# A two-layer decoder on one core: the recurrence's outputs summed by accumulating transposes, and a new table of lane turns

## The chip, the cores and the metric

The kernel runs on one core of one Trainium2 chip. The time is device microseconds of one execution, as the median of several. The program is one launch; its engines run instruction streams of their own and meet only at semaphores.

## The reference, cut to what matters

Four sequences of 512 positions with 128 features go through six sublayers, each added to its input and normalised: a long convolution (hyena), a masked attention over 77 context rows, a feed-forward net with quantised weights, a selective recurrence, an attention with 16 heads over the same context, and a net that picks experts by product keys. All is float32. The change lies in the recurrence:

```python
    u, res = (x_and_res[..., :d_inner], x_and_res[..., d_inner:])
    u = jax.nn.silu(u)
    delta = jax.nn.softplus(u @ W_delta + b_delta)
    Bm = u @ W_B
    Cm = u @ W_C
    A = -jnp.exp(A_log)

    def step(h, inp):
        d_t, B_t, C_t, u_t = inp
        dA = jnp.exp(d_t[..., None] * A)
        h = dA * h + d_t[..., None] * B_t[:, None, :] * u_t[..., None]
        y_t = jnp.einsum('bdn,bn->bd', h, C_t)
        return (h, y_t)
    ...
    y = jnp.swapaxes(ys, 0, 1) + u * D_param
    y = y * jax.nn.silu(res)
    return y @ W_out
```

Here d_inner is 256 and n runs over 16 states. y is the sum over the 16 states of h times C.

## The kernel before

**Lanes and passes.** The four sequences are done in two passes of two. The two sequences of a pass are lanes 0 and 1. Each lane has half of PSUM (four banks of 512 columns, `PS[s]`) and an arena of its own in SBUF (`mem[s]`), whose pieces are reused from sublayer to sublayer. Lane 0's arena also holds `key_pick`, which both lanes read in the experts.

**The order.** Each engine has one program, written as a generator per lane. A generator yields between turns: a turn is a few instructions of one lane with their waits. `in_turn` (line 604) merges the two generators by a table, `LANE_RUNS` (line 576): for each engine a list of numbers, the first the number of turns of lane 0, the next of lane 1, then lane 0 again, and so on. The order on every engine is thus fixed ahead, and an engine that waits for one lane holds up the other lane's turns behind it. The numbers that the yields give (clock and stage) are not used by `in_turn`.

**Sublayers.** A lane's turns run through hyena, cross0 (masked attention) and bitffn, with `memory` (keys and values of the second attention) merged in; I call these four the front. Then come scan (the recurrence, with folded_keys merged in on TensorE and ScalarE), cross1 (the second attention) and experts.

**The recurrence.** The scan runs along time on VectorE, for 256 channels as two halves of 128 partitions. ScalarE makes dA for each state by two exponentials (line 1205) and delta times u times B with time on the partitions, four instructions (line 1217). TensorE turns that product into banks 2 and 3 by eight transposes (line 863). VectorE scans over both halves at once (line 1551), reading banks 2 and 3; so the transposes of the next state wait for the scan of this one. GpSimd multiplies the states by C (line 1789), with C of the state spread over the partitions by a DMA that SyncE issues (line 685, two buffers, so the load for state n + 2 waits for the product of state n). TensorE sums the products over the states in banks 0 and 1 with plain matmuls against the identity, two of 512 columns for a state (line 870). The semaphore `y_acc` counts these sums; GpSimd waits for it before it writes a product buffer again. At the end VectorE adds u times D and multiplies by the gate (lines 1557 and 1561), and TensorE applies W_out (line 877).

**The second attention.** The products with a_q (line 945) are squared (line 1260) and summed (line 1591) for the norms. Then eight sets of eight heads follow one another: scores (line 958), maxima (lines 1602 and 1604), eight exponentials with their sums (line 1272), weights turned (line 971, copied at 1614) and multiplied with the values (line 981). Banks 0 and 1 hold the scores of one set.

**The experts.** For each of 4 blocks of 128 positions and 8 heads, 1024 sums of two key scores are made by TensorE and ScalarE (line 1029), by ScalarE alone (line 1316) or by VectorE (line 1712), cut at a threshold on VectorE (line 1729) and added up over the heads, turned, by accumulating transposes on TensorE (line 1076). VectorE multiplies the sums by the experts' values (line 1698), TensorE makes the outputs (line 1048). Best keys and thresholds come from VectorE (lines 1663 to 1689). A residual and its normalisation (lines 1380, 1363, 1366, 1368, GpSimd's 1769, and 1375, which makes the new x) end each sublayer. The two convolutions of hyena start at lines 1400 and 1403.

Of the kernel before, what the change touches and what calls it, by code (L numbers as in the profile page):

```python
# [26 lines left out]
P = 128  # L27
# [45 lines left out]
def decoder(nc, x, ctx_1024, mask_BxSxS2_ik1, L0_attn_w_in, L0_attn_b_in, L0_attn_w_conv,  # L73
# [43 lines left out]
    with ExitStack() as ctx:  # L117
# [108 lines left out]
        def per_lane(**sizes):  # L226
            made = [carve(mem[s], sizes) for s in range(LANES)]
            return [[m[name] for m in made] for name in sizes]
# [28 lines left out]
        _, AT, MX, NM, SM, RD = per_lane(  # L257
            front=(P, (6 * DJ * S,), F32), at=(P, (3, 4, P), F32), mx=(P, (8,), F32), nm=(P, (8,), F32),
            sm=(P, (2, 8), F32), rd=(P, (2, 8), F32))
        _, KW = per_lane(front=(P, (10 * DJ * S,), F32), kw=(P, (H, C), F32))  # L260
        _, QSQ = per_lane(front=(P, (3 * DJ * S,), F32), qsq=(P, (2, H, E), F32))

# [28 lines left out]


        TURNS = dict(
            x_loaded=16, ctx_loaded=16, mask_loaded=16, stored=16, x_ready=6, turned=14, xT_ready=8,
            u_ready=6, conv0=2, v1_ready=1, y_ready=1, v3_ready=1, o_ready=4, var_ready=14, rstd_ready=14,
            s_ready=9, l_ready=9, p_ready=9, pT_ready=1, q_ready=5, qT_ready=5, h_ready=4, hpre_ready=4,
            g_ready=8, silu_u=2, silu_r=2, d_ready=2, bc_ready=2, delta_ready=2, bc_sb=2,
            bc_out=16, C_even=128, C_odd=128, dA_ready=16, dz_ready=16, dbu_done=16, scan_done=16,
            hc_done=16, y_acc=16, yg_ready=1, k_ready=5, ksq_ready=2, kn_ready=1, kT_ready=1, v_ready=3,
            v_sb=3, qsq_ready=4, xr_ready=1, sim_ready=4, sim_sb=4, wh_ready=32, wh_used=32, z_ready=8,  # L300
            g_sb=8, hw_ready=4, pair_full=18, pair_free=18, aq_ready=4, own_done=26, pn_ready=8, wT_ready=12,
            asum_ready=6, softplus_step=4, kvar_ready=1, krstd_ready=1, m_sb=2, ssq_done=4,
# [262 lines left out]
        for s in range(LANES):  # L565
            for k in range(NB):
# [7 lines left out]
        MEM = dict(k=14.5, kT=32.0, v=(36.5, 38.5, 42.5), stage=4.5)  # L574

        LANE_RUNS = dict(
            sync=("1 1 4 4 5 1 1 1 1 2 1 1 2 1 1 2 2 2 1 4 2 1 1 1 4 4 5 3 2 1 2 1 1 1 1 3 2 1 1 4 1 1 1"),
            tensor=("1 2 2 1 3 1 1 3 3 1 1 1 4 6 5 5 5 1 1 1 1 2 1 1 1 2 1 2 7 1 2 1 2 2 2 3 1 1 1 2 3 1 1 "
# [7 lines left out]
            scalar=("2 2 2 2 3 3 3 1 1 1 3 5 5 3 3 2 1 1 1 1 4 2 6 1 1 4 2 1 2 4 4 1 3 3 2 2 1 4 2 2 4 2 2 "  # L586
# [5 lines left out]
            vector=("3 3 3 1 1 2 2 1 1 3 2 1 2 1 1 2 3 1 2 2 3 2 1 1 1 1 1 3 5 2 1 5 3 1 2 1 1 1 1 2 1 1 2 "  # L592
# [7 lines left out]
            gpsimd=("2 2 2 1 1 2 1 1 1 1 5 1 1 1 1 2 1 1 2 1 1 2 2 2 2 2 1 3 1 1 1 1 3 1 3 2 2 1 1 2 1 1 1 "  # L600
                "2 1 1 1 4 1 1 2 2 2 1 1 2 1 1 1 1 5 3 2 1 2 1 1 1 1 3 2 1 1 1 1 1 1 2 1 2 1 1 2 1 1 2 "
                "2 1 1 2 2 1 1 2 1 1 1 1 1 1 1 3 1"))

        def in_turn(program, lane_runs):

# [103 lines left out]
        def pe_program(block):  # L709
            @block.tensor  # L710
            def _(pe):
                w = Signals(pe)

                def G(n, s):
                    return sg[n][s]
# [99 lines left out]
                def scan(s, b):  # L815
# [37 lines left out]
                    for n in range(NS + 1):  # L853
                        if n < NS:
                            yield (3.7, 4.0)[s] + n
                            w.next(G("dz_ready", s))
                            if n == 0:
                                w.next(G("xT_ready", s))
                            else:
                                w.next(G("scan_done", s))  # L860
                            for j in range(DJ):
                                for k in range(NB):
                                    mm = pe.transpose(ps[:, 2 + j, k * P:(k + 1) * P],  # L863
                                                      DZ[s][:, n % 2, k, j * P:(j + 1) * P], ident[:])
                            mm.then_inc(G("dbu_done", s), 1)
                        if n >= 1:
                            yield (4.2, 4.8)[s] + n
                            w.next(G("hc_done", s))
                            for j in range(DJ):
                                mm = pe.matmul(ps[:, j, :], ident[:], HC[s][:, (n - 1) % 2, j, :],  # L870
                                               start=(n == 1), stop=(n == NS), skip_group_check=True)
                            mm.then_inc(G("y_acc", s), 1)
                    yield 6 + NS
                    w.next(G("yg_ready", s))
                    for k in range(NB):
# [126 lines left out]
                def experts(s, b):  # L1002
# [17 lines left out]
                    def key_sums(k, h):  # L1020

                        pair("sum", k, h)
                        if k == 0:
                            w.reach(G("sim_sb", s), NB)
                            if s == 0 and h == 0:
                                pe.wait_ge(p_toe, 48 + 16 * b)
                        rows = slice(h % 2 * 2 * NK, (h % 2 + 1) * 2 * NK)
                        for half in range(2):
# [69 lines left out]
        def act_program(block):  # L1098
            @block.scalar
            def _(act):  # L1100
# [63 lines left out]
                def scan(s, b):  # L1164
# [32 lines left out]
                    for n in range(NS):  # L1197
# [18 lines left out]
                        for k in range(NB):  # L1216
                            ins = nc.scalar.activation(DZ[s][:, n % 2, k, :], DUT[s][:, k, :], ACT.Identity,  # L1217
                                                       scale=BT[s][:, k, n:n + 1])
                        ins.then_inc(G("dz_ready", s), 1)

                def memory(s, b):
                    ps = PS[s]
# [129 lines left out]
        def dve_program(block):  # L1352
            @block.vector
            def _(dve):
# [155 lines left out]
                def scan(s, b):  # L1510
# [41 lines left out]
                                                     dA[s][:, n % 2].rearrange(flat), dbu.rearrange(flat), 0.0,  # L1552
                                                     ALU.mult, ALU.add).then_inc(G("scan_done", s), 1)
                    yield 5 + NS
                    w.next(G("y_acc", s), NS)
                    for j in range(DJ):
                        ins = nc.vector.scalar_tensor_tensor(out=TU[s][:, j, :], in0=UU[s][:, j, :],
                                                             scalar=m_D[:, j:j + 1], in1=ps[:, j, :],
# [290 lines left out]
```

## Time and profile before

| | us |
|---|---|
| median of three runs | 1086.77 (1086.48 to 1087.21) |
| the profiled execution | 1088.1 |
| span of its instructions | 1086.3 |
| TensorE busy | 826.3 |
| VectorE busy | 792.0 |
| ScalarE busy | 685.0 |
| GpSimd busy | 300.2 |

In the profile PE is TensorE's matmuls and PEld its weight loads, DVE is VectorE, ACT is ScalarE, POOL is GpSimd and SP is SyncE. Busy time is a sum over the whole span; a window shows the same for a stretch. PEclk is the clock that TensorE was granted, as a share of full speed (2.4 GHz); half of it is 1.2 GHz. A plain float32 matmul stands as two records, a transpose as one. The mean granted clock over the span is 0.883.

### The profile page before, as it was taken

The numbers are of one execution on the slowest core, as the hardware profiler recorded it, in microseconds if no ns is written. First come the engines' busy times: TensorE is split into PE (matmuls) and PEld (weight loads), VectorE is DVE, ScalarE is ACT, GpSimd is POOL, SyncE is SP. The second block draws the span as 40 slices with busy tenths as digits, with TensorE's granted clock in tenths as the row PEclk, the third lists the DMA queues.
The fourth block names the chain that finished last, engine by engine and source line by source line (L and its number), as shares of the span: only waits on it lengthen the run. The fifth ranks groups of instructions, "written<-read, shape, count | busy, mean of one in ns | idle before, by whom it ended". The sixth has DMA issues, their size and how long they took to land.

```text
span 1086.3 us, 13053 instructions
## 1 busy us (share of the span) xinstructions
PE 826.3 (76%) x4184; PEld 555.8 (51%) x4184; DVE 792.0 (73%) x1651; ACT 685.0 (63%) x2029; POOL 300.2 (28%) x175
## 2 busy tenths in 40 slices
PE   1667377889878699898876638678888879988982
PEld 1556144555546545666664524345554664565662
DVE  1188865767855559998987984567766666999994
ACT  1421558998368666956832254889836967887660
POOL 3021102678446410000012210258743740000000
PEclk9877578999989899989897858799999989989897
DMA  9200001222100000000000000122210000000000
GB/s 239 61 1 0 1 22 41 78 88 68 40 0 2 0 1 1 1 18 18 1 11 11 1 0 22 48 61 88 72 46 1 1 1 0 1 1 1 1 1 20
DMA packets 27246, 29.00 MB, mean 27 GB/s; under 512 B 7220, under 2 KB 17194, under 8 KB 27178
## 3 DMA queue, kind: packets, MB, share of 16 engines
q1 hardware_dynamic: 25208, 26.20, 8.3%
q10 hardware_dynamic: 1970, 1.97, 0.7%
q8 instruction: 33, 0.54, 0.2%
q14 instruction: 35, 0.29, 0.1%
HBM read 26.33 MB, written 1.84 MB: 26 GB/s over the span
## 4 chain that ended last, share of the span: by engine, by line
DVE 37%; PE 27%; ACT 13%; POOL 8%; issue 7%; DMA 2%; POOLq 0%; SPq 0%; DVEq 0%; ACTq 0%
DVE mem L1729 10%; POOL mem L1789 7%; ACT mem L1272 6%; DVE mem L1712 5%; DVE mem L1551 3%; ACT mem L1316 2%; PE ps L870 2%; PE ps L1076 2%; PE ps L958 2%; PE ps L906 2%; PE ps L1029 2%; PE ps L863 2%; DVE mem L1698 2%; DVE mem L1663 1%; PE ps L1040 1%
## 5 line engine op out<-in xcount | busy, mean ns | idle before, releaser
L1769 POOL TENSOR_TENSOR rs<-ve,minus_half 128x4 f32<-128x4 f32 (+1 forms) x56 | 89.8, 1604 | 586.2 <-DVE ve L1368 514.1
L1551 DVE TENSOR_TENSOR_SCAN mem<-mem,ps 128x1024 f32<-128x1024 f32 x64 | 144.6, 2279 | 66.9 <-PE ps L863 65.8
L1789 POOL TENSOR_TENSOR mem<-mem 128x1024 f32<-128x1024 f32 x64 | 151.5, 2377 | 127.9 <-DVE mem L1551 123.8
L1316 ACT ACTIVATE mem<-mem 128x32 f32<-128x32 f32 x768 | 166.9, 310 | 5.7 <-PE ps L1076 5.7
L1729 DVE SCALAR_TENSOR_TENSOR mem<-mem 128x1024 f32<-128x1024 f32 x128 | 160.2, 1277 | 12.1 <-ACT mem L1316 11.1
L1076 PE MATMUL ps<-ident,mem 128*128 128x128 f32 x1024 | 143.0, 293 | 30.9 <-DVE mem L1729 29.3
L1107 ACT ACTIVATE mem<-ps 128x512 f32<-128x512 f32 (+6 forms) x120 | 87.8, 742 | 116.2 <-PE ps L1029 44.9
L1076 PEld LDWEIGHTS ps<-ident,mem 128*128 128x128 f32 x1024 | 122.7, 151 | 69.8 <-DVE mem L1729 47.9
L870 PE MATMUL ps<-mem,ident 128*128 128x512 f32 x256 | 127.1, 631 | 16.2 <-POOL mem L1789 16.1
L1272 ACT ACTIVATE mem<-ps,mem,rs 128x77 f32<-128x77 f32 x256 | 102.3, 442 | 27.9 <-DVE mem L1604 27.8
L1217 ACT ACTIVATE mem<-mem 128x256 f32<-128x256 f32 x256 | 107.0, 494 | 0.1
L1205 ACT ACTIVATE mem<-mem,m_A 128x511 f32<-128x511 f32 x128 | 83.8, 710 | 29.9 <-DVE mem L1551 28.8
L863 PEld LDWEIGHTS ps<-ident,mem 128*128 128x128 f32 x512 | 60.7, 148 | 54.7 <-issue 41.4
L863 PE MATMUL ps<-ident,mem 128*128 128x128 f32 x512 | 69.4, 285 | 25.1 <-DVE mem L1551 16.9
L1029 PE MATMUL ps<-mem 64*128 64x512 f32 x160 | 81.0, 627 | 6.3 <-ACT mem L1107 6.1
L870 PEld LDWEIGHTS ps<-mem,ident 128*128 128x128 f32 x256 | 46.8, 198 | 62.8 <-issue 39.9
L1712 DVE TENSOR_TENSOR mem<-mem 128x1024 f32<-128x1024 f32 x64 | 77.2, 1216 | 0.0
L1272 ACT ACTIVATION_READ_ACCUMULATOR mem<-ps,mem,rs 128x1 f32 x256 | 59.0, 231 | 0.0
L958 PE MATMUL ps<-mem,xT 128*128 128x308 f32 x128 | 44.2, 473 | 18.9 <-ACT mem L1272 18.2
L1800 POOL TENSOR_TENSOR mem<-mem 128x616 f32<-128x616 f32 x32 | 39.0, 1217 | 55.6 <-DVE mem L1623 55.5
L1029 PEld LDWEIGHTS ps<-mem 64*128 64x128 f32 x160 | 27.3, 190 | 37.5 <-issue 28.1
L981 PE MATMUL ps<-vw,mem 128*128 128x128 f32 (+1 forms) x320 | 45.3, 283 | 0.0
(229 smaller groups left out, 1291.2 us busy)
## 6 DMA issues: line engine op xcount, KB each, us to landing
mem<-bc_rows SPq DMA_DIRECT2D x64, 256.0 KB, 3.2
mem<-in_x_dram SPq DMA_DIRECT2D x4, 256.0 KB, 3.3
mem<-key_rows SPq DMA_DIRECT2D x2, 512.0 KB
out_dram<-x SPq DMA_DIRECT2D x4, 256.0 KB, 2.3
mem<-in_mask_BxSxS_ik_dram SPq DMA_DIRECT2D x4, 154.0 KB, 3.8
mem<-n_L_ffn_expert_down_dram SPq DMA_DIRECT2D x1, 512.0 KB
mem<-in_L_xattn_Wo_dram SPq DMA_DIRECT2D x1, 512.0 KB
mem<-in_L_xattn_Wv_dram ACTq DMA_DIRECT2D x1, 512.0 KB
```

Source lines behind the costliest of these rows:

```text
L863: mm = pe.transpose(ps[:, 2 + j, k * P:(k + 1) * P], DZ[s][:, n % 2, k, j * P:(j + 1) * P], ident[:])
L870: mm = pe.matmul(ps[:, j, :], ident[:], HC[s][:, (n - 1) % 2, j, :], start=(n == 1), stop=(n == NS), skip_group_check=True)
L1029: mm = pe.matmul(ps[:, 2 + half, :], SIMT[s][rows, k % 2, h // 2, :], key_pick[rows, half * (NK // 2):(half + 1) * (NK // 2), :] .rearrang ...
L1076: mm = pe.matmul(ps[:, e // 4, (e % 4) * P:(e % 4 + 1) * P], WH[s][:, (k * PH + h) % WB, e * P:(e + 1) * P], ident[:], start=(h == 0 and e ...
L1217: ins = nc.scalar.activation(DZ[s][:, n % 2, k, :], DUT[s][:, k, :], ACT.Identity, scale=BT[s][:, k, n:n + 1])
L1272: ins = nc.scalar.activation(SC[s][:, k % 2, h, :], ps[:, i // 4, i % 4 * C:(i % 4 + 1) * C], ACT.Exp, scale=RS[s][:, k * H + h:k * H + h ...
L1316: ins = nc.scalar.activation(WH[s][:, n % WB, i * NK:(i + 1) * NK], sims[:, 1, h, :], ACT.Identity, bias=sims[:, 0, h, i:i + 1])
L1551: nc.vector.tensor_tensor_scan((HS, TU)[n % 2][s][:].rearrange(flat), dA[s][:, n % 2].rearrange(flat), dbu.rearrange(flat), 0.0, ALU.mult, ...
L1712: summed[n] = own(nc.vector.tensor_tensor(WH[s][:, n % WB, :].rearrange("p (i j) -> p i j", i=NK), spread(views(k)[:, 0, h, :], 2, NK), sp ...
L1729: nc.vector.scalar_tensor_tensor(out=wh, in0=wh, scalar=TH[s][:, k % 2, h:h + 1], in1=wh, op0=ALU.is_ge, op1=ALU.mult).then_inc(G("wh_read ...
L1769: nc.gpsimd.tensor_tensor(RS[s][0:rows, i * n:(i + 1) * n], VE[s][0:rows, i * n:(i + 1) * n], minus_half[0:rows, 0:n], ALU.pow)\
L1789: nc.gpsimd.tensor_tensor(HC[s][:, n % 2], (HS, TU)[n % 2][s][:], spread(CQ[s][:, n % 2, :], 1, DJ), ALU.mult)\
```

## The change

Four things are changed.

The sum over states on TensorE is made turned: instead of two matmuls of 512 columns with the identity as weights, eight transposes of 128x128 blocks accumulate the product's turned blocks in banks 0 and 1, with the positions on the partitions.

At the end ScalarE copies the turned sum (128x1024) into a new piece of the arena, `yT`, and TensorE turns it back with eight transposes into banks 0 and 1; VectorE's end of the recurrence waits for these. That is one more turn on ScalarE and one on TensorE for each lane and pass.

In the experts, TensorE's wait for `key_pick` stands in both lanes' programs, where only lane 0's had it.

The table of lane runs is new for every engine.

```diff
+        _, YT = per_lane(front=(P, (10 * DJ * S,), F32), yT=(P, (NB, DI), F32))
...
-            x_loaded=16, ctx_loaded=16, mask_loaded=16, stored=16, x_ready=6, turned=14, xT_ready=8,
+            x_loaded=16, ctx_loaded=16, mask_loaded=16, stored=16, x_ready=6, turned=14, xT_ready=9,
...
-            hc_done=16, y_acc=16, yg_ready=1, k_ready=5, ksq_ready=2, kn_ready=1, kT_ready=1, v_ready=3,
+            hc_done=16, y_acc=17, yg_ready=1, k_ready=5, ksq_ready=2, kn_ready=1, kT_ready=1, v_ready=3,
...
-            sync=("1 1 4 4 5 1 1 1 1 2 1 1 2 1 1 2 2 2 1 4 2 1 1 1 4 4 5 3 2 1 2 1 1 1 1 3 2 1 1 4 1 1 1"),
+            sync=("1 1 4 4 14 1 1 13 2 1 4 1 15 18 1 1"),
...
+            tensor=("3 3 3 1 1 3 3 1 1 1 3 1 1 5 5 5 3 2 1 1 1 2 2 1 2 3 33 1 1 1 1 1 1 1 2 2 1 1 2 2 1 2 "
...
+                "3 2 4 2 3 1 48"),
+            scalar=("4 4 3 3 3 1 1 1 2 1 1 4 3 1 2 4 3 2 1 2 5 1 4 4 1 2 1 3 33 2 1 6 1 2 2 2 1 2 3 3 1 2 "
...
+                "1 3 1 2 1 6 1 2 1 3 1 11 1 1 3 3 13 1 38"),
+            vector=("3 2 1 1 2 2 1 1 3 4 2 1 2 1 1 2 2 1 2 4 2 1 2 2 1 2 1 1 1 1 5 5 17 1 1 1 1 1 1 2 2 1 "
...
+                "2 1 2 2 1 1 1 2 1 7 1 3 2 3 1 1 1 1 1 4 1 1 1 3 2 1 1 1 1 1 59"),
+            gpsimd=("2 2 2 1 1 2 1 1 1 1 16 1 1 3 1 3 2 1 1 1 2 2 1 1 2 2 1 1 1 1 2 1 1 14 8 1 3 1 1 1 4 1 "
+                "1 1 1 1 6 1 1 1 4 1 2 2 1 2 2 1 1 2 2 3 1 2 1 18 1 1"))
...
                             w.next(G("hc_done", s))
-                            for j in range(DJ):
-                                mm = pe.matmul(ps[:, j, :], ident[:], HC[s][:, (n - 1) % 2, j, :],
-                                               start=(n == 1), stop=(n == NS), skip_group_check=True)
+                            for k in range(NB):
+                                for j in range(DJ):
+                                    at = k % 2 * DI + j * P
+                                    mm = pe.matmul(ps[:, k // 2, at:at + P],
+                                                   HC[s][:, (n - 1) % 2, j, k * P:(k + 1) * P], ident[:],
+                                                   start=(n == 1 and at == 0), stop=(n == NS and at == 3 * P),
+                                                   is_transpose=True, skip_group_check=True)
                             mm.then_inc(G("y_acc", s), 1)
+                    yield 4.9 + NS
+                    w.next(G("xT_ready", s))
+                    for j in range(DJ):
+                        for k in range(NB):
+                            mm = pe.transpose(ps[:, j, k * P:(k + 1) * P], YT[s][:, k, j * P:(j + 1) * P], ident[:])
+                    mm.then_inc(G("y_acc", s), 1)
...
-                            if s == 0 and h == 0:
+                            if h == 0:
                                 pe.wait_ge(p_toe, 48 + 16 * b)
...
+                    yield 4.85 + NS
+                    w.next(G("y_acc", s), NS)
+                    copy(YT[s][:].rearrange("p (a b) c -> p a (b c)", a=2), ps[:, 0:2, :], G("xT_ready", s))
...
-                    w.next(G("y_acc", s), NS)
+                    w.next(G("y_acc", s), NS + 1)
```

## Rows read from the trace of the kernel before

**Rows 1.** The page: busy us of each engine, and the loads of C.

```profile
PE 826.3 (76%) x4184; PEld 555.8 (51%) x4184; DVE 792.0 (73%) x1651; ACT 685.0 (63%) x2029; POOL 300.2 (28%) x175
...
mem<-bc_rows SPq DMA_DIRECT2D x64, 256.0 KB, 3.2
```

**Rows 2.** Windows by stage: length, busy us (x instructions) by engine, clock, DMA.

```profile
core 0: us, PE busy (x) PEld busy (x) DVE busy (x) ACT busy (x) POOL busy (x), PEclk, DMA share, GB/s
173.00:286.00 113.00, 94.91 (x430) 56.02 (x428) 84.79 (x52) 92.30 (x187) 77.21 (x33) 0.95 0.23 71
286.00:396.00 110.00, 87.75 (x428) 59.08 (x429) 63.72 (x177) 70.80 (x281) 46.33 (x28) 0.91 0.02 6
396.00:552.00 156.00, 136.31 (x739) 95.63 (x738) 143.80 (x317) 114.17 (x432) 1.97 (x1) 0.92 0.03 7
562.00:689.00 127.00, 80.70 (x410) 55.72 (x410) 92.03 (x253) 56.29 (x97) 19.84 (x15) 0.74 0.04 12
```

**Rows 3.** Groups by line: busy us, mean ns of one, idle before and its releasers.

```profile
L1076 PE MATMUL ps<-ident,mem 128*128 128x128 f32 x1024 | 143.0, 293 | 30.9 <-DVE mem L1729 29.3 <-ACT mem L1325 0.8
L870 PE MATMUL ps<-mem,ident 128*128 128x512 f32 x256 | 127.1, 631 | 16.2 <-POOL mem L1789 16.1
...
L1260 ACT ACTIVATE mem<-ps 128x1024 f32<-128x1024 f32 x16 | 16.1, 1034 | 14.5 <-PE ps L945 14.5
```

**Rows 4.** The chain that ended last, first pass: start us, us, what.

```profile
235.62 2.37 POOL mem L1789
...
238.03 1.98 PE ps L870 x4
...
254.83 2.56 ACT mem L1205 x4
257.39 3.20 ACT mem L1217 x8
...
301.84 3.30 ACT mem L1272 x16
```

**Rows 5.** Timeline, first scans of the first pass: start us, us, engine, line, idle before.

```profile
172.13 1.07 PE L863 MATMUL ps<-ident,mem 128*128 128x128 f32 x8
...
173.35 2.27 DVE L1551 TENSOR_TENSOR_SCAN mem<-mem,ps 128x1024 f32<-128x1024 f32 x1
...
177.36 2.29 DVE L1551 TENSOR_TENSOR_SCAN mem<-mem,ps 128x1024 f32<-128x1024 f32 x1 [1.74 <-PE ps L863]
```

**Rows 6.** Timeline, first scans of the second pass.

```profile
687.62 1.97 PE L863 MATMUL ps<-ident,mem 128*128 128x128 f32 x8 [3.31 <-ACT mem L1217]
689.63 2.29 DVE L1551 TENSOR_TENSOR_SCAN mem<-mem,ps 128x1024 f32<-128x1024 f32 x1 [6.47 <-PE ps L863]
...
692.06 1.94 PE L863 MATMUL ps<-ident,mem 128*128 128x128 f32 x8 [2.47 <-DVE mem L1551]
...
694.41 3.78 PE L870 MATMUL ps<-mem,ident 128*128 128x512 f32 x4 [0.41 <-POOL mem L1789]
...
697.99 1.26 PE L863 MATMUL ps<-ident,mem 128*128 128x128 f32 x8
```

**Rows 7.** Timeline of DVE where the first pass ends, both lanes.

```profile
548.53 1.21 DVE L1698 TENSOR_TENSOR mem<-ps,mem 128x1024 f32<-128x1024 f32 x1
...
557.48 1.11 DVE L1375 TENSOR_SCALAR x<-r,mv,rs 128x128 f32<-128x128 f32 x4 [0.90 <-POOL rs L1769]
...
568.58 1.12 DVE L1375 TENSOR_SCALAR x<-r,mv,rs 128x128 f32<-128x128 f32 x4 [1.12 <-POOL rs L1769]
```

**Rows 8.** Timeline of DVE: lane 0's x and its first head, both passes.

```profile
367.86 1.11 DVE L1375 TENSOR_SCALAR x<-r,mv,rs 128x128 f32<-128x128 f32 x4
...
396.28 1.28 DVE L1729 SCALAR_TENSOR_TENSOR mem<-mem 128x1024 f32<-128x1024 f32 x1
...
891.45 2.00 DVE L1375 TENSOR_SCALAR x<-r,mv,rs 128x128 f32<-128x128 f32 x4 [1.02 <-POOL rs L1769]
...
910.04 1.28 DVE L1729 SCALAR_TENSOR_TENSOR mem<-mem 128x1024 f32<-128x1024 f32 x1
```

**Rows 9.** The chain that ended last: the last head, from which the end follows.

```profile
1061.34 1.27 DVE mem L1729
```

More of the change, by code:

```diff
@@ L576, in decoder @@
         LANE_RUNS = dict(
-            sync=("1 1 4 4 5 1 1 1 1 2 1 1 2 1 1 2 2 2 1 4 2 1 1 1 4 4 5 3 2 1 2 1 1 1 1 3 2 1 1 4 1 1 1"),
-            tensor=("1 2 2 1 3 1 1 3 3 1 1 1 4 6 5 5 5 1 1 1 1 2 1 1 1 2 1 2 7 1 2 1 2 2 2 3 1 1 1 2 3 1 1 "
[7 rows of a table removed]
-            scalar=("2 2 2 2 3 3 3 1 1 1 3 5 5 3 3 2 1 1 1 1 4 2 6 1 1 4 2 1 2 4 4 1 3 3 2 2 1 4 2 2 4 2 2 "
[5 rows of a table removed]
-            vector=("3 3 3 1 1 2 2 1 1 3 2 1 2 1 1 2 3 1 2 2 3 2 1 1 1 1 1 3 5 2 1 5 3 1 2 1 1 1 1 2 1 1 2 "
[7 rows of a table removed]
-            gpsimd=("2 2 2 1 1 2 1 1 1 1 5 1 1 1 1 2 1 1 2 1 1 2 2 2 2 2 1 3 1 1 1 1 3 1 3 2 2 1 1 2 1 1 1 "
-                "2 1 1 1 4 1 1 2 2 2 1 1 2 1 1 1 1 5 3 2 1 2 1 1 1 1 3 2 1 1 1 1 1 1 2 1 2 1 1 2 1 1 2 "
-                "2 1 1 2 2 1 1 2 1 1 1 1 1 1 1 3 1"))
+            sync=("1 1 4 4 14 1 1 13 2 1 4 1 15 18 1 1"),
+            tensor=("3 3 3 1 1 3 3 1 1 1 3 1 1 5 5 5 3 2 1 1 1 2 2 1 2 3 33 1 1 1 1 1 1 1 2 2 1 1 2 2 1 2 "
[6 rows of a table added]
+            scalar=("4 4 3 3 3 1 1 1 2 1 1 4 3 1 2 4 3 2 1 2 5 1 4 4 1 2 1 3 33 2 1 6 1 2 2 2 1 2 3 3 1 2 "
[4 rows of a table added]
+            vector=("3 2 1 1 2 2 1 1 3 4 2 1 2 1 1 2 2 1 2 4 2 1 2 2 1 2 1 1 1 1 5 5 17 1 1 1 1 1 1 2 2 1 "
[6 rows of a table added]
+            gpsimd=("2 2 2 1 1 2 1 1 1 1 16 1 1 3 1 3 2 1 1 1 2 2 1 1 2 2 1 1 1 1 2 1 1 14 8 1 3 1 1 1 4 1 "
+                "1 1 1 1 6 1 1 1 4 1 2 2 1 2 2 1 1 2 2 3 1 2 1 18 1 1"))
         def in_turn(program, lane_runs):
```

32 rows, old and new, of tables (scalar, tensor, vector) are left out of this document.

## The prediction

> **What bounds the kernel now.** I read the page's busy shares first [rows 1]: no engine is over 76% of the span, so no single engine sets the time and the stages have to be read apart. The windows by stage do that [rows 2]. In the recurrence (173 to 286 us) ACT works 92.3 of 113 us; in the attention after it (286 to 396) nothing is over 80%; in the experts (396 to 552) DVE works 143.8 and PE 136.3 of 156; in the sublayers ahead of the second recurrence (562 to 689) DVE works 92.0 of 127 and the clock is 0.74. The same four stages return in the second pass. Both lanes stand in the same stage at the same time, so each stage fills one engine and leaves the others half idle. The third view, the groups of instructions [rows 3], gives the load of each engine per lane and pass (four such in the span).
>
> **The change, part by part.** *The sums y.* Per state, four records of 512 columns become eight transposes. Four records take 1.98 us [rows 4]; eight transposes of line 863, the same kind of instruction, 1.07 us at the full clock [rows 5]. 64 times 0.91 is 58 us of PE. In the recurrence as it stands this is worth nothing: ACT is the full engine there (32 exponentials of 0.64 us and 64 products of 0.40 us [rows 4] make 46.1 us per lane and pass, 92 for two), and it hides what PE saves. Added per lane and pass: a copy of 128x1024 on ACT (1.03 us, as line 1260 [rows 3]), eight transposes (1.07) and two handovers, 2.3 us on the lane's own path less the 0.9 that the last sum saves. Net 1.4; it is in steps 4 and 9. Three waits come with it. The copy waits on ACT for the last sum, and behind it in ACT's order stands lane 1's copy of the turned delta times u (line 1210); TensorE's eight wait for that copy, with lane 1's first transposes of line 863 behind them, which wait for line 1210 in any case; VectorE waits for the eight, with lane 1's first scan behind. Lane 1 loses 1 to 3 us at its start, in step 3's bounds.
>
> *The second wait on p_toe* costs nothing: that load was issued for lane 0, whose heads run far ahead.
>
> *The table.* Each number is a run of steps of one lane, and the next is the other lane's. Read so, it no longer keeps the lanes together. SP's starts 1 1 4 4 14: lane 0 issues all its loads of C before lane 1's third. VectorE's has lane 0's sixteen scans in a row, and only then lane 1's step that makes delta; lane 1's scans stand among lane 0's attention, lane 1's attention among lane 0's experts, lane 1's experts among lane 0's next front (hyena, attention, bitlinear), and lane 1's next front among lane 0's scans. VectorE's last run is 59 and TensorE's 48: lane 1's last experts stand alone. Every DMA keeps its count; on SP, lane 1's fourth load of C now stands behind lane 0's load of key_pick, which waits for lane 0's x after the recurrence. Line 1789 of lane 1 needs it only two iterations after that x, so its first scans hide it and I cost it at nothing; if that cover goes, it is the 3.2 us of one load [rows 1]. So the sum follows lane 1, which ends last.
>
> 1. First scan at 173.35 [rows 5]; the order ahead of it hardly differs.
> 2. Lane 0's sixteen scans alone. The next scan waits for the eight transposes, which wait for this scan. Scan to scan is 4.01 us in the first pass [rows 5] and 4.44 at the half clock (from transposes to transposes [rows 6]); with 2.29 of scan, 1.07 of transposes and 0.28 of handovers it is 3.64. I take 4.0: 64 us (58 to 74). ACT needs 2.88 an iteration and isn't the bound. To 237.
> 3. Lane 1's scans beside lane 0's attention, both ACT's: 46.1, eight sets of exponentials at 3.30 [rows 4] are 26.4, and copies, squares and loads of function tables about 9, an estimate from line 1260; 81.5 us. ACT's share was 82% over the recurrence; at 87% it is 94 us (82 to 102). To 331.
> 4. Lane 0 finishes its attention (14, estimated: 10 from the last product to x, as at an end of the experts [rows 7], and 4 for weights and product) and reaches its first head: 27 us from x in the first pass, 17 in the second [rows 8]; I take 24. To 369; it was 396.3.
> 5. Lane 0's 32 heads beside lane 1's attention. PE: half of 136.3, and of the attention at most half of 87.8 [rows 2], of which lane 1 has done some 7 by then: 105. DVE: half of 143.8 and at most half of 63.7: 104. PE ran at 87% in the experts, DVE at 92%: 120 or 113; I take 116 (108 to 124). To 485.
> 6. Lane 0's end stands in DVE's order ahead of lane 1's first head: product, residual, x (10 us [rows 7]), two convolutions (3), lane 1's best keys, thresholds and first sum (8): 21. To 506.
> 7. Lane 1's heads beside lane 0's front. DVE: 71.9 and half of 92.0, 117.9, at its 92%: 128 us (122 to 136). To 634. Then 15 us to lane 1's x. Lane 0's second recurrence starts at about 650, and started at 689.6 [rows 6].
> 8. Lane 1's front beside lane 0's scans. In step with the other lane, x to first scan took 120 us (569.70 to 689.63 [rows 6, 7]). I take 118 (100 to 140). To 767.
> 9. Lane 1's scans at 4.2 us (between the two clocks, with lane 0's work between them), 67 us; 18 us to its x, behind which VectorE's order puts lane 0's first head. To 852; it was 910.0 [rows 8].
> 10. As step 5, 116: 968. Then lane 1's heads alone: DVE 71.9 at 92% and some waits at the tile ends, which the other lane no longer covers, 80 us (73 to 92). To 1048. Last head to end, 25 us [rows 9]: 1073.
>
> What was profiled ran 1088.1 us around a span of 1086.3, and the median of the three runs is 1086.77, 1.3 below it. So 1073 of span is 1073 + 1.8 - 1.3, with roundings **1074 us**. The new order gains about 40 us in a pass, and the drain of lane 1 gives back some 25.
>
> **A row and a rule on the clock.** The first sixteen transposes of the second recurrence, with nothing else on PE, take 1.97 and 1.94 us for eight, the half clock of 1.2 GHz; the next eight, behind four records of plain matmul, 1.26 [rows 6]. The change takes the plain matmuls out of the recurrence, so lane 0's sixteen scans alone would run beside transposes only. The Trainium skill, TensorE: Matmul & The Clock Gate, section Part 4: PE-mode transpose, says that transposes don't count as work that brings the full clock; by it step 2 would lie at its slow end, and the trace agrees in these rows.
>
> **Rivals.** *Half clock (0.12).* With both groups of eight near 2, the second held by the product of the state before (2.37 us on POOL [rows 4]), two iterations take about 9.2 us: 4.6 each, 74 us in step 2. That is 10 us more, 1084. For it: rows 6. Against it: the experts, mostly transposes too, held 0.92 [rows 2], though plain matmuls stand among them.
>
> *Lane 1's second front is late (0.28), slower.* One front is nearly serial: half of 80.7, 92.0, 56.3 and 19.8 [rows 2] is 124 us in a row. Lane 0's scan holds DVE 54% of the time, so each of some 35 handovers to DVE waits 0.6 us on average: 146 us, 28 more than step 8, and 1102. In DVE's order lane 0's last experts stand behind it and lane 1's behind those, so each microsecond goes to the end. It decides from 131 us on. For it: fixed orders make both lanes wait. Against it: parts of the front (keys and values) lie beside it.
>
> *The stages fit each other (0.15).* With steps 2, 3, 5, 7 and 8 near their low ends (-4, -6, -5, -5, -14), it is 1040. For it: PE and ACT are under 65% in the stretch from 562 [rows 2]. Against it: no stage held DVE and PE both over 90% [rows 2].
>
> *The sums don't get cheaper.* Line 1076 accumulates transposes already, 143.0 us for 1024 [rows 3], 140 ns each, so I give this nothing.
>
> **The numbers.** The sum has 0.45, 1047 to 1098 by its bounds (steps 2, 3, 5, 7, 8 and 10, added as squares, the front up to 131); the rest 0.12, 0.28 and 0.15. A difference over 0.2% (2.2 us) can be told from none. Faster: four fifths of 0.45, 0.15 and nearly half of 0.12, 0.57. Slower: the late front, an eighth of 0.45 and a part of the half clock, 0.36. Between them 0.07. 1030 to 1114 leaves out a tenth at either end.
>
> **What would show it.** Lane 0's scans alone every 4.0 us from 173 to 237, lane 1's to about 331; first head near 369, second recurrence near 650, its first head near 852; in the end some 80 us of heads with DVE near 90% and nothing of the other lane. Line 870 at about 70 us instead of 127.1 [rows 3]. Wrong would be: scans that stay in pairs, a second recurrence that starts after 680, or a first head of the second pass after 880.

## The result, and the profile after

The changed kernel took 1142.10 us (median of 4 runs, 1141.24 to 1143.04), the kernel before 1086.97 beside it. The ratio is 1.0488 (95% interval 1.0454 to 1.0523): 55 us slower, where 13 us faster was forecast. The profiled execution has a span of 1140.9 us and a mean granted clock of 0.844.

First the page: busy time of each engine, then three groups (busy us, mean ns of one, idle time ahead of them and its releasers).

```profile
PE 825.2 (72%) x4472; PEld 605.1 (53%) x4472; DVE 823.1 (72%) x1651; ACT 696.6 (61%) x2039; POOL 315.7 (28%) x175
...
L1083 PE MATMUL ps<-ident,mem 128*128 128x128 f32 x1024 | 161.7, 314 | 55.0 <-DVE mem L1739 51.3
...
L1561 DVE TENSOR_TENSOR_SCAN mem<-mem,ps 128x1024 f32<-128x1024 f32 x64 | 146.2, 2284 | 60.0 <-PE ps L860 58.1
...
L869 PE MATMUL ps<-ident,mem 128*128 128x128 f32 x512 | 80.0, 307 | 45.2 <-POOL mem L1799 45.1
```

The sums (line 869, before 870) fell from 127.1 to 80.0 us [rows 3], where about 70 was forecast. DVE has the same 1651 instructions as before and is busy 31 us longer with them [rows 1]: some instruction of it must have become slower. The turning points stand in DVE's timeline (start us, us, engine, line, what, idle time before). In order: lane 0's first, sixth and last scan; lane 1's first; the first heads of lane 0 and of lane 1; in the second pass lane 0's first scan, lane 1's first and last; lane 0's first head; the last head.

```profile
176.03 2.29 DVE L1561 TENSOR_TENSOR_SCAN mem<-mem,ps 128x1024 f32<-128x1024 f32 x1 [6.46 <-PE ps L860]
...
195.21 2.29 DVE L1561 TENSOR_TENSOR_SCAN mem<-mem,ps 128x1024 f32<-128x1024 f32 x1 [1.25 <-PE ps L860]
...
230.55 2.29 DVE L1561 TENSOR_TENSOR_SCAN mem<-mem,ps 128x1024 f32<-128x1024 f32 x1 [1.25 <-PE ps L860]
244.21 2.28 DVE L1561 TENSOR_TENSOR_SCAN mem<-mem,ps 128x1024 f32<-128x1024 f32 x1
...
373.83 1.28 DVE L1739 SCALAR_TENSOR_TENSOR mem<-mem 128x1024 f32<-128x1024 f32 x1
...
508.22 1.28 DVE L1739 SCALAR_TENSOR_TENSOR mem<-mem 128x1024 f32<-128x1024 f32 x1 [1.46 <-ACT mem L1114]
...
652.63 2.29 DVE L1561 TENSOR_TENSOR_SCAN mem<-mem,ps 128x1024 f32<-128x1024 f32 x1 [1.45 <-PE ps L860]
...
796.08 2.29 DVE L1561 TENSOR_TENSOR_SCAN mem<-mem,ps 128x1024 f32<-128x1024 f32 x1 [1.34 <-PE ps L860]
...
877.25 2.29 DVE L1561 TENSOR_TENSOR_SCAN mem<-mem,ps 128x1024 f32<-128x1024 f32 x1 [2.49 <-PE ps L860]
...
894.75 1.28 DVE L1739 SCALAR_TENSOR_TENSOR mem<-mem 128x1024 f32<-128x1024 f32 x1
...
1116.87 1.28 DVE L1739 SCALAR_TENSOR_TENSOR mem<-mem 128x1024 f32<-128x1024 f32 x1
```

Up to 652 the forecast holds: the second recurrence starts 37 us earlier than before (689.63 [rows 6]). From that scan to the end it is 488 us; before it was 397, and 423 were forecast. The windows of that part (columns as in [rows 2]): lane 1's front beside lane 0's scans; the rest of that front; lane 1's scans; lane 0's heads beside lane 1's attention; lane 1's heads alone.

```profile
652.00:741.00 89.00, 58.72 (x357) 49.76 (x355) 73.45 (x90) 52.06 (x107) 42.49 (x21) 0.77 0.15 42
741.00:797.00 56.00, 40.68 (x210) 26.61 (x210) 35.36 (x79) 35.27 (x84) 13.71 (x8) 0.88 0.07 20
797.00:880.00 83.00, 59.13 (x357) 50.02 (x358) 61.64 (x69) 61.02 (x178) 50.91 (x26) 0.84 0.16 45
895.00:1022.00 127.00, 108.69 (x546) 75.14 (x545) 102.69 (x237) 92.64 (x357) 33.00 (x14) 0.91 0.00 1
1022.00:1118.00 96.00, 75.34 (x383) 55.13 (x381) 75.90 (x156) 55.75 (x214) 1.01 (x1) 0.82 0.01 4
```

DVE, which the forecast filled to 92% beside the heads, is at 81 and 79% in the last two, and at 83% in the first, where part of its busy time is no work, as the timelines of DVE and of POOL show.

```profile
701.82 3.13 DVE L1385 TENSOR_SCALAR mem<-mem,mv,rs 128x128 f32<-128x128 f32 x4
...
718.48 2.38 DVE L1470 TENSOR_SCALAR st<-st 128x4 f32<-128x4 f32 x1
...
738.53 2.29 DVE L1561 TENSOR_TENSOR_SCAN mem<-mem,ps 128x1024 f32<-128x1024 f32 x1 [1.25 <-PE ps L860]
...
757.87 1.12 DVE L1385 TENSOR_SCALAR x<-r,mv,rs 128x128 f32<-128x128 f32 x4 [0.43 <-POOL rs L1779]
```

```profile
701.97 2.37 POOL L1799 TENSOR_TENSOR mem<-mem 128x1024 f32<-128x1024 f32 x1 [1.18 <-DVE mem L1561]
...
718.47 2.36 POOL L1799 TENSOR_TENSOR mem<-mem 128x1024 f32<-128x1024 f32 x1 [1.22 <-DVE mem L1561]
...
737.36 2.36 POOL L1799 TENSOR_TENSOR mem<-mem 128x1024 f32<-128x1024 f32 x1 [1.17 <-DVE mem L1561]
```

Four normalisings (line 1385) take 1.12 us at 757, with POOL idle, and 3.13 at 701, where POOL's product of state and C starts 0.15 us after them; an instruction on 128x4 elements takes 2.38 us, as long as the product's 2.36. A scan that began at 738.53, in the middle of a product, takes its usual 2.29, and it reads one of its operands from PSUM. Summed over DVE's timeline between 647 and 741, the time above each instruction's shortest is some 15 us. POOL waits for the scan ("<-DVE mem L1561"), so the product starts when DVE turns from the scan to the next thing. In the order of before that was mostly the other lane's scan, now it is the other lane's front.

The Trainium skill, SBUF — State Buffer, section Who interferes with whom, states such a rule: VectorE's second pair of SBUF ports is GpSimd's only one, and one that uses it locks out the other for a whole instruction. These rows agree: the small instruction that began with a product of 2.36 us took 2.38.

### The profile page after: what moved, and what is told of

Same layout as the page of the kernel before. It is cut to its first block, busy times and chain, and to the rows that moved or that the text cites. A ratio compares the mean times of both kernels' runs of the same rounds, so it can differ in the third digit from the quotient of the medians.

```text
span 1140.9 us, 13645 instructions
## 1 busy us (share of the span) xinstructions
PE 825.2 (72%) x4472; PEld 605.1 (53%) x4472; DVE 823.1 (72%) x1651; ACT 696.6 (61%) x2039; POOL 315.7 (28%) x175
## 3 DMA queue, kind: packets, MB, share of 16 engines
q10 hardware_dynamic: 1970, 1.97, 0.6%
## 4 chain that ended last, share of the span: by engine, by line
PE 26%; ACT 19%; DVE 18%; issue 12%; POOL 2%; POOLq 0%; DVEq 0%; ACTq 0%
ACT mem L1326 7%; ACT mem L1282 6%; PE ps L1036 4%; PE ps L1083 4%; DVE mem L1561 4%; PE ps L1047 2%; DVE mem L1739 2%; PE ps L860 2%; POOL mem L1799 2%; ACT mem L1114 2%; PE ps L965 2%; PE ps L1055 1%; ACT mem L1224 1%; PE ps L952 1%; DVE x L1385 1%
## 5 line engine op out<-in xcount | busy, mean ns | idle before, releaser
L1779 POOL TENSOR_TENSOR rs<-ve,minus_half 128x4 f32<-128x4 f32 (+1 forms) x56 | 96.5, 1724 | 487.5 <-DVE ve L1378 391.1
L1083 PE MATMUL ps<-ident,mem 128*128 128x128 f32 x1024 | 161.7, 314 | 55.0 <-DVE mem L1739 51.3
L1561 DVE TENSOR_TENSOR_SCAN mem<-mem,ps 128x1024 f32<-128x1024 f32 x64 | 146.2, 2284 | 60.0 <-PE ps L860 58.1
L1083 PEld LDWEIGHTS ps<-ident,mem 128*128 128x128 f32 x1024 | 136.8, 163 | 92.7 <-DVE mem L1739 72.8
L1114 ACT ACTIVATE mem<-ps 128x1024 f32<-128x1024 f32 (+6 forms) x124 | 91.7, 754 | 154.0 <-PE ps L1036 79.7
L1739 DVE SCALAR_TENSOR_TENSOR mem<-mem 128x1024 f32<-128x1024 f32 x128 | 164.0, 1286 | 27.2 <-ACT mem L1114 13.0
L860 PE MATMUL ps<-ident,mem 128*128 128x128 f32 x512 | 81.8, 312 | 49.1 <-DVE mem L1561 32.1
L869 PE MATMUL ps<-ident,mem 128*128 128x128 f32 x512 | 80.0, 307 | 45.2 <-POOL mem L1799 45.1
L860 PEld LDWEIGHTS ps<-ident,mem 128*128 128x128 f32 x512 | 67.8, 162 | 62.5 <-issue 44.0
L869 PEld LDWEIGHTS ps<-ident,mem 128*128 128x128 f32 x512 | 66.2, 159 | 58.5 <-POOL mem L1799 56.0
L1036 PE MATMUL ps<-mem 64*128 64x512 f32 x160 | 90.9, 693 | 8.2 <-ACT mem L1114 4.8
L1810 POOL TENSOR_TENSOR mem<-mem 128x616 f32<-128x616 f32 x32 | 47.5, 1485 | 153.3 <-DVE mem L1633 153.3
L1722 DVE TENSOR_TENSOR mem<-mem 128x1024 f32<-128x1024 f32 x64 | 79.9, 1248 | 0.0
L1282 ACT ACTIVATION_READ_ACCUMULATOR mem<-ps,mem,rs 128x1 f32 x256 | 54.3, 212 | 0.0
L1036 PEld LDWEIGHTS ps<-mem 64*128 64x128 f32 x160 | 30.0, 209 | 42.7 <-issue 32.0
```

Source lines behind the costliest of these rows:

```text
L860: mm = pe.transpose(ps[:, 2 + j, k * P:(k + 1) * P], DZ[s][:, n % 2, k, j * P:(j + 1) * P], ident[:])
L869: mm = pe.matmul(ps[:, k // 2, at:at + P], HC[s][:, (n - 1) % 2, j, k * P:(k + 1) * P], ident[:], start=(n == 1 and at == 0), stop=(n == N ...
L1036: mm = pe.matmul(ps[:, 2 + half, :], SIMT[s][rows, k % 2, h // 2, :], key_pick[rows, half * (NK // 2):(half + 1) * (NK // 2), :] .rearrang ...
L1083: mm = pe.matmul(ps[:, e // 4, (e % 4) * P:(e % 4 + 1) * P], WH[s][:, (k * PH + h) % WB, e * P:(e + 1) * P], ident[:], start=(h == 0 and e ...
L1114: ins = nc.scalar.activation(to, of, ACT.Copy, **kw)
L1282: ins = nc.scalar.activation(SC[s][:, k % 2, h, :], ps[:, i // 4, i % 4 * C:(i % 4 + 1) * C], ACT.Exp, scale=RS[s][:, k * H + h:k * H + h ...
```

## Experiments

**The two halves of the change apart.** First the sums in the old order: the changed kernel with the lane runs of before, into which the runs of the added steps are put.

```
-            vector=("3 2 1 1 2 2 1 1 3 4 2 1 2 1 1 2 2 1 2 4 2 1 2 2 1 2 1 1 1 1 5 5 17 ...
+            vector=("3 3 3 1 1 2 2 1 1 3 2 1 2 1 1 2 3 1 2 2 3 2 1 1 1 1 1 3 5 2 1 5 ...
```

> The turned sums, the copy and the turning back as in the changed kernel, with the lane runs of the kernel before; each added turn is put in where its lane's next turn of the same stage stands. Theory 'order' (the sums alone cost and gain little, the table made anew is what makes the kernel slower): 1080 to 1090 us, beside 1087 before and 1142 after; the first lane's first scan at 173 to 176 us, the two lanes' scans alternating as before. Rival 'sums' (transposing sums, the copy back or the longer loop of a state are what costs): 1115 us or more, and a scan-to-scan time of a lane pair above the 10.7 us of before. If the sums gain by themselves (80.0 us of TensorE time instead of 127.1 over all states): 1065 to 1080.

And the order with the old sums: the kernel before with the new lane runs.

```
-                            if s == 0 and h == 0:
+                            if h == 0:
                                 pe.wait_ge(p_toe, 48 + 16 * b)
...
-            sync=("1 1 4 4 5 1 1 1 1 2 1 1 2 1 1 2 2 2 1 4 2 1 1 1 4 4 5 3 2 1 2 1 1 1 1 3 2 1 1 4 1 1 1"),
+            sync=("1 1 4 4 14 1 1 13 2 1 4 1 15 18 1 1"),
```

> The kernel before with its matmul sums, in the changed kernel's lane runs (the turns that only turned sums need taken out of them). Theory 'order': 1135 us or more; if the new order is slow by itself and the turned sums make it a little less so, 1145 to 1175, with lane 0's lone scans of the first pass 4.0 to 4.5 us apart in place of 3.53. Rival 'sums': 1085 to 1105, close to the kernel before.

The first took 1103.1 us, ratio 1.0126 (1.0089 to 1.0164), the second 1149.7, ratio 1.0573 (1.0532 to 1.0614). So the table alone makes the kernel slower; with the sums it is some 8 us less slow, and the intervals of the two ratios, to 1.0523 and from 1.0532, just don't meet. Where a lane scans alone the sums do shorten the loop: 3.81 us from scan to scan with the old ones (196.66 to 238.59, eleven of them; 4.0 to 4.5 were expected) against 3.53 in the changed kernel. Whether that makes the 8 us was not followed to the end: in the two profiled executions the second recurrences start 4 us apart (652.6 and 656.7), 3 of which lie ahead of the first scan (176.0 and 179.3).

In the old order the sums cost 14 us, which neither theory had. The runs behind that ratio lie between 1093 and 1107 us; the profiled one took 1098.2, so its trace shows some 10 of the 14. Windows of the two recurrences in that order:

```profile
172.00:281.00 109.00, 74.91 (x563) 66.21 (x561) 79.32 (x49) 92.96 (x188) 73.78 (x32) 0.92 0.23 74
695.00:812.00 117.00, 84.92 (x556) 75.31 (x555) 79.50 (x51) 93.88 (x190) 72.57 (x32) 0.80 0.23 68
```

ACT's 93.0 us are what they were (92.30 [rows 2]) and so is the length, 107.1 us from the first scan to the last (107.9 before): what PE saves, ACT hides. The loss comes behind the last scan. Lane 1's last sum and its turning back on PE, DVE's next step behind them, and then that step in the kernel before:

```profile
284.67 1.70 PE L877 MATMUL ps<-ident,mem 128*128 128x128 f32 x7
287.91 7.13 PE L960 MATMUL ps<-a_q,xT 128*128 128x512 f32 x16 [0.69 <-ACT xT L1122]
294.88 1.04 PE L886 MATMUL ps<-ident,mem 128*128 128x128 f32 x8
...
296.02 1.41 DVE L1575 SCALAR_TENSOR_TENSOR mem<-mem,m_D,ps 128x512 f32<-128x512 f32 x2 [11.09 <-PE ps L886]
```

```profile
288.10 1.41 DVE L1557 SCALAR_TENSOR_TENSOR mem<-mem,m_D,ps 128x512 f32<-128x512 f32 x2 [1.55 <-PE ps L870]
```

The eight transposes stood behind lane 0's products of line 960. DVE's step came 16.4 us behind lane 1's last scan (279.63), before 6.9 (281.23), and the first head came at 402.1 (396.28 [rows 8]). So a second try had the turning back earlier in PE's order, in both passes, and the copy earlier in ACT's in the second (a stretch of either engine's runs):

```
-  tensor  ... 1 1 2 5 2 1 3 ...        scalar  ... 6 1 2 5 1 1 1 ...
+  tensor  ... 1 1 2 2 1 3 1 1 3 ...    scalar  ... 6 1 2 4 1 2 1 ...
```

> Turned sums in the old order once more, with lane 1's copy one ScalarE turn earlier in the second pass and its turning back on TensorE ahead of lane 0's remaining weight products. Theory 'the turned sums cost only the turning back at the end of a lane's states' (in the first try lane 1's last sum ended at 286.4 us, its turning back at 295.9; in the second pass 817.9 and 822.8): 3 to 8 us below the first try, so 1089 to 1098 as against its 1100, which is 1.00 to 1.01 of the kernel before. Rival 'the sums themselves are slower beside other work': within 2 us of the first try.

1094.5 us, ratio 1.0074 (1.0045 to 1.0102), by the ratios some 6 us below the first, though the intervals still overlap; first head at 399.1. As far as overlapping intervals can, that speaks for the first theory: in this order the sums cost what ends them, and gain nothing where ACT is full. Neither order with the new sums beats the kernel before.

**VectorE held by GpSimd.** The product of the second pass, in the changed kernel and, as the control, in the kernel before:

```
-  nc.gpsimd.tensor_tensor(HC[s][:, n % 2], (HS, TU)[n % 2][s][:],
-                          spread(CQ[s][:, n % 2, :], 1, DJ), ALU.mult)
+  nc.gpsimd.tensor_tensor(HC[s][:, n % 2, :, 0:wide], (HS, TU)[n % 2][s][:, :, 0:wide],
+                          spread(CQ[s][:, n % 2, 0:wide], 1, DJ), ALU.mult)
```

> The changed kernel, whose GpSimd product of state and C in the second pass takes 64 of 512 columns (it leaves out the rest of y there; every instruction still issues). Theory 'VectorE is held while GpSimd works': lane 1's second front, 647 to 796 us before the edit, is 20 to 30 us shorter, the four normalising instructions of 1.1 us that took 3.1 us in it are back at 1.1 to 1.3, and the kernel ends at 1085 to 1115. Rival 'order' (the lanes wait on each other's turns): the front stays at 140 to 150 us and the end at 1125 to 1142, though the 3.1 us ones may be short again. Rival 'clock' (the granted clock of 0.77 between 652 and 741): clock and front both unchanged.

> The kernel before with the same cut of GpSimd's product in the second pass (64 of 512 columns, the rest of y left out), as the control. Theory 'VectorE is held while GpSimd works': a gain here too but a smaller one, 5 to 15 us, since the long instructions beside the product are fewer. Rival 'order': 0 to 5 us, as in the changed kernel.

1115.6 and 1072.9 us, one run each, as for every edit from here on: 26 and 14 less. In the changed kernel the long normalisings are gone (timeline of DVE), with lane 1's first scan at 782 and its last at 853:

```profile
695.41 1.24 DVE L1385 TENSOR_SCALAR mem<-mem,mv,rs 128x128 f32<-128x128 f32 x4
...
782.02 2.29 DVE L1561 TENSOR_TENSOR_SCAN mem<-mem,ps 128x1024 f32<-128x1024 f32 x1 [1.34 <-PE ps L860]
```

Lane 1's front, taken from its normalised x to its first scan, fell from 150.2 (645.84 to 796.08) to 136.4 us, and its scans from 81.2 to 71.4; 20 to 30 us were expected of the front. The time above each instruction's shortest falls with them, from some 16 to 3 us in the front and from some 11 to 2 in the scans. So the hold is real, and it is nearly all of the 14 + 10 us. The product's own length (2.4 us, now 0.5) and the clock (0.85 between 646 and 728, where it was 0.77) have at most the rest.

But the control gains 14 as well, 2 of them ahead of the second recurrence, where nothing was edited, though the excess of DVE's instructions in its second recurrence was only some 4 us. With both lanes' scans in turn the product itself seems to be part of the loop (116.1 us from first scan to last, with light products 106.2), which is argued and not shown. The two kernels still lie 43 us apart, so the hold is the smaller part of the loss. A higher clock did not make the front shorter where the sums are the old ones: that kernel with the new runs has 0.86 in lane 0's scans, as against 0.77, and they take 91 us where the changed kernel's take 88, its front 153.7. PE has more to do there (67.6 us, 58.7 in the changed kernel), so this speaks against the clock as the cause and does not rule it out:

```profile
657.00:748.00 91.00, 67.58 (x293) 41.70 (x291) 73.24 (x90) 51.56 (x106) 42.35 (x20) 0.86 0.13 41
```

**What the overlap hides.** Lane 0's sixteen states of the second pass all ahead of the steps of lane 1's front that stood among them (a stretch of VectorE's runs; the other engines' likewise):

```
-  vector  ... 1 5 2 2 1 1 1 1 2 3 2 1 1 1 1 2 1 1 2 2 1 2 2 1 1 3 ...
+  vector  ... 1 5 16 17 1 3 ...
```

> The changed kernel with lane 0's 16 states of the second pass all ahead of the turns of lane 1's front that stood among them, on each engine. Lane 0's scans: all theories 57 to 60 us (3.53 each, as in the first pass) from 652 on, so to 710. Theory 'overlapping them gains nothing' (VectorE held by GpSimd and turns waiting on each other): lane 1's front then takes 85 to 100 us by itself, its first scan at 790 to 810 (796 in the changed kernel), the end at 1125 to 1150. Rival 'the front is long by itself, whatever stands beside it': 130 us or more after the scans, first scan of lane 1 at 840 or later, the end at 1180 or more.

1164.7 us. Timeline of DVE, lane 0's first and last scan, lane 1's first, and the windows:

```profile
654.33 2.29 DVE L1561 TENSOR_TENSOR_SCAN mem<-mem,ps 128x1024 f32<-128x1024 f32 x1 [1.44 <-PE ps L860]
...
709.62 2.29 DVE L1561 TENSOR_TENSOR_SCAN mem<-mem,ps 128x1024 f32<-128x1024 f32 x1 [1.25 <-PE ps L860]
...
818.14 2.29 DVE L1561 TENSOR_TENSOR_SCAN mem<-mem,ps 128x1024 f32<-128x1024 f32 x1 [1.34 <-PE ps L860]
```

```profile
654.00:712.00 58.00, 35.42 (x242) 28.47 (x240) 36.59 (x16) 42.13 (x87) 35.38 (x16) 0.92 0.26 69
716.00:818.00 102.00, 62.63 (x315) 44.27 (x314) 59.27 (x152) 44.63 (x96) 18.35 (x12) 0.75 0.04 11
```

The scans alone take 58 us and the front 102 after them, with 4 us of lane 0's last sum between; some 6 more of the front lie ahead of the scans, so alone it is some 108 us. One after the other that is 164 us from first scan to first scan, mixed it was 143.5. So the overlap does gain, 20 of the 58 us; the theory that it gains nothing falls, as does the rival. The next two ask what holds back the rest.

```
-  nc.vector.tensor_tensor_scan((HS, TU)[n % 2][s][:].rearrange(flat), ...
+  wide = 128 if b and not s else DJ * S
+  nc.vector.tensor_tensor_scan((HS, TU)[n % 2][s][:].rearrange(flat)[:, 0:wide], ...
```

> The changed kernel, with lane 0's scans of the second pass over 128 of 1024 columns (it leaves out the rest of the recurrence there); everything else of the overlapped stretch stays, GpSimd's product and the turns' order too. Lane 1's front took 149 us beside the scans (647 to 796) and about 108 alone. Theory 'VectorE and the one-lane loop': a scan of 2.29 us with 1.25 us left before the next takes in only about 1.25 us of other VectorE work per state, 20 us in all, so the front stands behind the scans; short scans take some 30 us off VectorE, and the front ends at 760 to 770, the kernel at 1106 to 1118. Rival 'the written order on TensorE and ScalarE': the front's turns stand behind lane 0's turns whatever the scan takes, first scan of lane 1 at 785 or later, the end above 1130.

> The changed kernel with both cuts at once: lane 0's scans of the second pass over 128 of 1024 columns, and GpSimd's products of the second pass over 64 of 512 (both leave out the rest of the recurrence there). Lane 1's second front took 149 us in the changed kernel, 135 with the light products, 128 with the short scans, about 108 with nothing beside it. Theory 'two separate prices, VectorE held by GpSimd and VectorE's own scans, that add up': 149 - 14 - 21 = 114, so 110 to 118 us, lane 1's first scan at 757 to 765. Rival 'both cuts take away the same wait': 125 to 130 us, first scan at 772 to 777. Lane 1's scans after it take 70 to 74 us as with the light products alone.

Lane 1's first scan with short scans, and with both cuts:

```profile
775.09 2.29 DVE L1562 TENSOR_TENSOR_SCAN mem<-mem,ps 128x1024 f32<-128x1024 f32 x1 [1.34 <-PE ps L860]
```

```profile
761.24 2.29 DVE L1562 TENSOR_TENSOR_SCAN mem<-mem,ps 128x1024 f32<-128x1024 f32 x1 [1.34 <-PE ps L860]
```

With short scans the kernel took 1122.0 us and lane 1's front 133.1 (from 641.96): 17.1 less, between the two theories, though DVE has 30 us less to do. The clock in lane 0's scans was 0.78, so the 17 us are not the clock's. With both cuts it took 1101.6 us, the front 118.7 (from 642.52), a little over the 110 to 118 expected: the 21 us in that expectation left out that x itself came earlier with short scans, and they are 17. The prices add: 150.2 - 13.8 - 17.1 is 119.3. So they are two. What is left is still some 10 us above the front alone: lane 0's other work beside it, and the 0.42 us that a short scan takes, not tried apart.

**The lone heads.** Two loads taken off lane 1's last experts: ScalarE's sums, and VectorE's.

```
-  for i in range(quarter * NK // 4, (quarter + 1) * NK // 4):
+  for i in range(quarter * NK // 4, quarter * NK // 4 + (1 if b and s else NK // 4)):
```

> The changed kernel, whose ScalarE sums for lane 1's last experts take 4 of 32 activations each (it leaves out the rest of those sums; the other heads are whole). Lane 1's lone heads took 96 us (from 1022 to the last at 1117). Theory 'in the lone stretch the copies of the product sums stand behind ScalarE's own sums': 85 to 90 us there, the end 6 to 11 us earlier. Rival 'one lane's loop (product, sum on TensorE, copy, product) and the granted clock of 0.82 set it': 93 to 96 us, the end within 3 us.

```
-  WH[s][:, n % WB, :].rearrange("p (i j) -> p i j", i=NK), ...
+  WH[s][:, n % WB, 0:few * NK].rearrange("p (i j) -> p i j", i=few), ...      (few = 2 if b and s else NK)
```

> The changed kernel, with VectorE's own sums for lane 1's last experts over 64 of 1024 columns (it leaves out the rest of those sums): 16 instructions of 1.22 us become about 0.15, 14 to 17 us off VectorE's 75.9 in the lone stretch of 96 us. Theory 'the lone heads are set by VectorE, with gaps': the stretch falls to 80 to 85 us, the end to 1126 to 1131. Rival 'one lane's loop through TensorE and ScalarE sets them': 92 us or more, the end at 1137 to 1142.

The first took 1143.3 us, the second 1137.0. The same window of both, to be held against the last window of the changed kernel above:

```profile
1022.00:1118.00 96.00, 75.45 (x390) 56.22 (x389) 75.97 (x156) 20.81 (x46) 1.97 (x1) 0.82 0.01 3
```

```profile
1022.00:1118.00 96.00, 77.33 (x409) 58.38 (x408) 62.22 (x158) 56.97 (x216) 1.01 (x1) 0.86 0.01 4
```

35 us of ACT's work less change nothing: it was idle time anyway. 13.7 us less on DVE bring the last head from 1116.87 to 1109.57, 7.3 us, which lies between the two theories: somewhat over half of what DVE saves comes out, and the rest turns into waits. The clock was 0.86 in place of 0.82 there and may have a part in the 7.3. Waits of the changed kernel there (us in total, times, longest):

```profile
ACT mem L1114 <- PE ps L1036: 22.1, 8, 3.9
PE ps L1083 <- DVE mem L1739: 17.1, 11, 2.6
DVE mem L1739 <- ACT mem L1114: 8.3, 4, 2.9
DVE mem L1708 <- PE ps L1083: 5.9, 3, 3.5
```

PE waits for the head that DVE cuts at the threshold (line 1739), ACT's copy for PE's sums, DVE for the copy. With one lane there is no other head to fill in; that is read from these rows and was not tried. How much of it is the granted clock of 0.82 was not tried apart.

## Why the prediction was wrong

*The sums* saved 47 us of PE where 58 were worked out, and in the old order ACT hid them, as said. The end of a recurrence was given 1.4 us more. In the new order that is about right: from a lane's last scan to DVE's next step for it 11.1, 10.6, 9.2 and 8.2 us, with the old sums in the same order 7.7, 10.5, 7.7 and 7.0, so 1.6 more on average. In the old order it cost more: from the last scan of the first pass to the first head 122.5 and 119.1 us in the two tries, 115.1 before. *The table* does what was read from its runs, lane by lane.

*Steps 1 to 7* hold where they end: lane 1's scans to 332 (331), lane 0's first head 373.8 (369), lane 1's 508.2 (506), the second recurrence 652.6 (650). That is in part errors that cancel: the first scan came 3 us late, step 2 took 56.8 us, not 64 and below its range, and step 3 99.5, not 94. In step 2 the scans came every 3.53 us, near the sum of their parts (3.64), since the clock rose.

*Step 8* failed, "I take 118", by 31 us: from x to first scan it took 150.2 us, 149.1 from the end of x, as the 118 was counted. Laid beside lane 0's scans the front pays 17 us for their hold on DVE, and 14 for DVE's wait on GpSimd's products, which the prediction did not have at all, though the trace of before had such rows (DVE's timeline, then POOL's):

```profile
185.62 1.20 DVE L1539 TENSOR_TENSOR mem<-mem 128x1024 f32<-128x1024 f32 x1
...
186.98 3.13 DVE L1542 TENSOR_TENSOR mem<-mem 128x1024 f32<-128x1024 f32 x1
```

```profile
185.78 3.25 POOL L1789 TENSOR_TENSOR mem<-mem 128x1024 f32<-128x1024 f32 x1 [3.70 <-DVE mem L1551]
```

The instruction of line 1542, which began inside the product, took 3.13 us, and its like, which began ahead of it, 1.20. The 118 came from a stretch of before in which both lanes are in their fronts, with no scan and no product beside them. That the two prices make up just what was missing is partly luck: with both cuts the front took 118.7, but alone some 108. A lane that scans alone leaves 1.25 us of DVE between two scans; sixteen of them are 20 us, and 20 of the 58 is what the overlap gained. The two agree in size only: short scans, which freed 30 us of DVE, brought 17. The rival of the late front had the mechanism of the scans and, at 146 us, nearly the size; of its two parts one was unnamed.

*Step 9*: lane 1's scans 81.2 us for 67; 10 of the 14 went with the light products (71.4), nearly all of it the same hold. The 18 us to the first head were 17.5.

*Step 10*: 222 us from lane 0's first head to the last for 196. The forecast carried DVE's 92% over from two lanes that run the same stage; staggered it had 81%, and 79% alone, where 80 us were given and some 95 taken. The light products have little part in it: the last head came 28.7 us earlier with them, lane 1's last scan 23.9. Nor has the clock much beside the attention: that run had 0.97 there, where the changed kernel had 0.91, and still took 218 us from the first head to the last. That a part of DVE's time in the lone heads can go without the end coming earlier is shown; how the 26 us divide between the loop of one lane, the written order and the clock stays open.

Summed from 1073: 3 up to the second recurrence, 26 more from there to lane 1's first scan (31 from x, which came 2 early while the recurrence came 3 late), 14 in step 9, 26 in step 10 and 1 less at the end make the 1141 measured. Of the signs of being wrong that the prediction named, one came: a first head of the second pass after 880 (894.75).

## What to carry to other kernels

An overlap is worth about what the other stage leaves free on the engine that both need, and not the whole stage: here 20 us of a stage of 58, as much as the sixteen gaps of 1.25 between its scans, though no run shows that it is the gaps that set it. Before two stages are laid beside each other, look which instructions of one run slower beside which engine of the other; here a product on GpSimd stretched VectorE's normalising from 1.1 to 3.1 us, and a scan not at all. A utilisation read from two lanes in step does not carry over to one lane alone.

## What the hardware showed that was not expected

Besides the hold, the clock. PE in lane 0's first lone scans, where it does nothing but transposes:

```profile
178.46 1.94 PE L860 MATMUL ps<-ident,mem 128*128 128x128 f32 x8 [2.47 <-DVE mem L1561]
...
180.81 1.97 PE L869 MATMUL ps<-ident,mem 128*128 128x128 f32 x8 [0.41 <-POOL mem L1799]
182.88 1.70 PE L860 MATMUL ps<-ident,mem 128*128 128x128 f32 x8
185.23 1.09 PE L869 MATMUL ps<-ident,mem 128*128 128x128 f32 x8 [0.65 <-POOL mem L1799]
```

And the window of the rest of these scans:

```profile
195.00:233.00 38.00, 22.83 (x170) 17.98 (x168) 25.31 (x12) 31.92 (x62) 25.15 (x12) 1.00 0.25 72
```

Eight transposes go from 1.97 us, the 1.2 GHz level (granted clock 0.50 between 174 and 183), to 1.09, the 2.4 GHz one, with no plain matmul among them, and the granted clock is 1.00 from 195 to 233. The prediction's rule from the Trainium skill, TensorE: Matmul & The Clock Gate, section Part 4: PE-mode transpose, that transposes don't bring the full clock, does not hold in these rows, and the half-clock rival fell with it.
